# Moving the G product, the turns and one of ScalarE's groups by one place in a cross-network kernel

### What is the reference?

```python
def _cin_layer(X0, Xi, W, b):            # X0: (512, 39, 16); Xi: (512, Fi, 16)
    H = W.shape[0]                       # 128
    F0_, Fi = (X0.shape[1], Xi.shape[1])
    Wr = W.reshape(H, F0_, Fi)
    return jnp.einsum('hjk,bjd,bkd->bhd', Wr, X0, Xi) + b[None, :, None]
...
Xi = X0
for W, b in Ws:                          # three layers
    Xi = _cin_layer(X0, Xi, W, b)
    res.append(Xi.sum(axis=2))
z = jnp.concatenate(res, axis=1)
...
h = jnp.concatenate([z, dense_ctx], axis=1)
h = jnp.maximum(h @ W_top1 + b_top1, 0.0)
h = jnp.maximum(h @ W_top2 + b_top2, 0.0)
y = h @ W_top3
```

### Which lines change?

Four constants change. The G product moves from place 8 to place 9 of each chunk, the x0 turn from 36 to 35, the two turns from 22 and 31 to 23 and 32. The third A of a chunk moves from place 6 to place 5, and the D that was at 5 stands at 6. Counts of A and D stay 4 and 6. On ACT a place is worked through in the order: squares, split of x1, its group, copy of a turn, copy of G, diagonals, copy of x0.

```diff
-GROUPS = "ADDADDADAD"
+GROUPS = "ADDADADDAD"
...
-G_AT = 8
+G_AT = 9
 DIAGONAL_AT = [2, 4, 7, 9, 11, 12, 13, 15]
 X1_AT = 35
-X0_AT = 36
+X0_AT = 35
...
-TURN_AT = [22, 31]
+TURN_AT = [23, 32]
```

### What does the profiler show before the change?

One profiled execution on the slowest core, in us unless ns is written; L12 is line 12 of the kernel. 1 busy time (PEld: TensorE's weight loads), 2 busy tenths in 40 slices (PEclk: granted clock), 3 DMA queues, 4 the chain that ended last, 5 costly groups with the idle time before them and its releaser, 6 DMA issues.

```text
span 729.8 us, 11257 instructions
## 1 busy us (share of the span) xinstructions
PE 666.9 (91%) x3093; PEld 504.1 (69%) x3093; DVE 574.4 (79%) x1727; ACT 498.5 (68%) x1476; POOL 517.3 (71%) x485
## 2 busy tenths in 40 slices
PE   3766999989998999999998999999999999999998
PEld 2445677666776787767776787767777787776865
DVE  2627889978899848998999848998998948888820
ACT  2636677767867748777867748777868648787622
POOL 6775888987888748887888748887856526566630
PEclk9877999999999999999999999999999999999999
DMA  7220000000000000000000000000000200000000
GB/s 247 78 75 4 4 4 3 4 3 4 4 4 2 3 2 4 3 4 3 2 4 3 3 3 4 3 4 3 3 2 0 94 2 1 0 1 2 1 1 0
DMA packets 8776, 10.72 MB, mean 15 GB/s; under 512 B 3792, under 2 KB 7504, under 8 KB 8457
## 3 DMA queue, kind: packets, MB, share of 16 engines
q1 hardware_dynamic: 3593, 8.68, 3.5%
q0 software_dynamic: 5120, 1.32, 2.0%
HBM read 9.99 MB, written 0.00 MB: 14 GB/s over the span
## 4 chain that ended last, share of the span: by engine, by line
PE 58%; POOL 21%; DVE 9%; issue 7%; ACT 5%; DMA 0%; POOLq 0%; SPq 0%; DVEq 0%; ACTq 0%
PE bank L724 13%; PE bank L726 12%; PE bank L725 12%; POOL feat L346 11%; POOL sum_a L355 7%; DVE sum_d L613 6%; PE bank L747 5%; PE bank L739 4%; ACT products L451 4%; PE bank L692 2%; PE bank L699 2%; PE bank L700 2%; POOL sum_half L355 2%; PE bank L706 2%; DVE z_low L581 1%
## 5 line engine op out<-in xcount | busy, mean ns | idle before, releaser
L613 DVE SCALAR_TENSOR_TENSOR sum_d<-bank,x0T,sum_d 128x128 f32<-128x128 f32 x1280 | 347.0, 339 | 22.1 <-PE bank L726 20.7
L451 ACT ACTIVATE products<-bank,x0T 128x128 f32<-128x128 f32 x768 | 222.4, 385 | 145.9 <-PE bank L726 143.7
L724 PE MATMUL bank<-w_high,x_high 128*128 128x512 f32 (+1 forms) x640 | 279.7, 437 | 22.0 <-DVE sum_d L613 19.2
L725 PE MATMUL bank<-w_low,x_high 128*128 128x512 f32 (+1 forms) x640 | 249.4, 390 | 0.0
L726 PE MATMUL bank<-w_high,x_low 128*128 128x512 f32 (+1 forms) x640 | 249.3, 390 | 0.0
L346 POOL DMA_INDIRECT feat<-in_tables,idx x160 | 172.8, 1080 | 34.7 <-issue 20.7
L355 POOL TENSOR_TENSOR sum_a<-products 128x512 f32<-128x512 f32 x64 | 86.4, 1350 | 105.8 <-ACT products L451 105.6
L724 PEld LDWEIGHTS bank<-w_high,x_high 128*128 128x128 f32 x640 | 122.4, 191 | 52.1 <-DVE sum_d L613 16.7
L725 PEld LDWEIGHTS bank<-w_low,x_high 128*128 128x128 f32 x640 | 122.2, 191 | 24.8 <-issue 0.2
L726 PEld LDWEIGHTS bank<-w_high,x_low 128*128 128x128 f32 x640 | 121.5, 190 | 25.3
L613 DVE SCALAR_TENSOR_TENSOR sum_d<-bank,x0T,first_products 128x128 f32<-128x128 f32 x256 | 72.0, 342 | 59.4 <-ACT first_products L451 32.6
(11 more groups left out here) (67 smaller groups left out, 550.2 us busy)
## 6 DMA issues: line engine op xcount, KB each, us to landing
feat<-in_tables,idx POOLq DMA_INDIRECT x160, 2.4
G<-in_w SPq DMA_DIRECT2D x1, 2496.0 KB, 9.4
w_sb<-in_w SPq DMA_DIRECT2D x1, 2496.0 KB, 9.9
feat<-in_wt SPq DMA_DIRECT2D x1, 768.0 KB, 4.6
feat<-in_wt SPq DMA_DIRECT2D x1, 512.0 KB, 6.0
G<-in_w0a SPq DMA_DIRECT2D x1, 448.0 KB, 3.4
G<-in_w0b SPq DMA_DIRECT2D x1, 448.0 KB, 4.1
G<-in_selections SPq DMA_DIRECT2D x1, 438.3 KB, 5.1
```

What stands on the lines that cost most here:

```text
L451: last = nc.scalar.activation(dst[:, at + i * HID:at + (i + 1) * HID], src[:, i * HID:(i + 1) * HID], ACT.Copy, scale=x0_column(t, c, j))
L613: nc.vector.scalar_tensor_tensor(sum_d[:, n % 2, at], src[:, at], x0_column(t, c, j), so_far, ALU.mult, ALU.add).then_inc(d_done, 1)
L724: mm(dst, x1_high[:, t % 2, at], w1_high[:, cols], start=True, stop=False)
L725: mm(dst, x1_high[:, t % 2, at], w1_low[:, cols], start=False, stop=False)
```

### What were the times without the change?

| | before |
|---|---|
| time, median of 3 runs | 730.33 us (729.03 to 731.37) |
| the profiled execution, its own time | 731.59 us |
| its span in the trace | 729.8 us |
| PE busy | 666.9 us (91%) |
| DVE busy | 574.4 us (79%) |
| POOL busy | 517.3 us (71%) |
| ACT busy | 498.5 us (68%) |
| mean granted TensorE clock | 0.979 |

### Faster or slower?

Change in run time: -2.6%.

| | before | after |
|---|---|---|
| time, median of 3 runs | 730.33 us (729.03 to 731.37) | 711.32 us (709.60 to 712.50) |
| ratio after / before | | 0.9738 (95% interval 0.9698 to 0.9779) |
| the profiled execution, its own time | 731.59 us | 709.60 us |
| its span in the trace | 729.8 us | 707.5 us |

What follows compares the result with a forecast made beforehand. The prediction took PE to pace the kernel, with DVE a close second. From 730.3 us it took 18 us freed on PE and added 8 us given back, making 720 us; it named 721 us, 8 in 10 between 713 and 730.

Steps and rivals of the forecast that it cites:

- Where PE is bound and by which waits: Where the change acts, PE paces the kernel, DVE a close second; PE rarely idles, then waiting for a hand-over partner.
- That frees about 18 us on PE: At bank_m hand-overs: x0 copy wait (11.4 us) vanishes, x2T wait loses 5 us, G copy wait 2 us.
- I give back 8 us: Where DVE is busy 39.02 of 40 us, an earlier PE waits for sum_d instead, costing 8 us.
- its tight tiles: About half of the tiles, those with the splits of the next rows, where DVE is nearly always busy.
- the mechanism that the forecast feared: Where DVE is nearly always busy, an earlier PE only fills the ring, then waits for sum_d; 8 us given back.
- The forecast's other side: D groups at 6 and 7, z_low at 8: PE waits 0.3 us more in 64 chunks, about 735 us; slower: 0.10.

### Why was the prediction wrong?

**What set the outcome.** The main cause of the 19 us is that the G product (x2T times the diagonal of x0) no longer starts late. It shares one PSUM bank with the x0 turn, which transposes the next tile's x0, and with the turns of the gathered rows, and it reads x2T from POOL. At place 8 of a chunk it was due 1.6 us after the x0 turn had used the bank, with a ScalarE group of 1.14 us ahead of the copy, and it was due before POOL had finished the last chunk of a tile. Above the regular 0.23 us from one start to the next, PE lost 23.1 us ahead of the G products before and 0.8 us after. Moving the G product from 8 to 9 alone gave 15.1 us (716.21 us beside 731.27 us), moving all places 18.3 us (712.99 us), the whole change 19.0 us.

**Where PE is bound and by which waits: right.** The forecast named the copy of x0 behind a ScalarE group, x2T and the copy of G as the waits that the change removes. After it none of the three has a row left, and pushing the x0 turn to 38 in the changed kernel brought the first back (22.5 us of waits where there had been 11.4 us, and 14.9 us of time).

**"That frees about 18 us on PE": the step that failed.** The forecast summed 11 of 11.4 us of idle time for x0, 5 of 6.7 us for x2T and 2 of 3.1 us for G. Less these 18 us and with 8 us given back it came to 720 us, and named 721 us. By the times from start to start the change freed 29.0 us at these places, 24.9 us ahead of the G product and 4.1 us ahead of the turns, and 28.8 us in a second trace of the changed kernel. With 29 us in place of 18 us and the forecast's own 8 us given back, its sum comes to 709 us; 711.32 us was measured. An estimate of where the 11 us were lost: 3.2 us as all 21.2 us of the rows went and not 18 us; some 5.3 us as a row of idle time understates a late matmul, since the modelled end of the one before reaches 0.16 us past the next regular start (0.81 us of idle time was 0.98 us lost), 33 times; and 2.5 us because the second matmul of a G product starts 0.37 us after the first where the first was late, and 0.27 us where it was not. In the Trainium skill, TensorE: Matmul & The Clock Gate, part 2, says of phase 5, the overlap, that the drain of one matmul runs under the fill of the next, so that in a stream the gap is set by the columns. This trace agrees: the records last 0.39 us and start 0.23 us apart at 512 columns. The page's own figure for that gap is 0.216 us; the trace decides here.

**"I give back 8 us": about right in size, wrong in the wait.** The forecast held that DVE, busy 39.02 us of 40 in one stretch, would make PE wait for sum_d instead. The spans shortened by 22.3 and 19.8 us where 29.0 and 28.8 us were freed, so 6.7 and 9.0 us were given back. That this is near 8 us is in part luck. The row of the wait for sum_d went from 19.2 us to 17.5 us, and to 19.8 us in the second trace. What grew in both traces was the wait for z_low, which DVE makes too (4.1 and 4.0 us by the starts, 0.5 to 4.2 us in its row), and the wait for z, which ScalarE makes (3.5 and 2.8 us, 2.6 us in its row). The matmuls on z_low that start 1.3 us after the one ahead of them, and not 0.23 us, stand in tiles 4, 6, 8 and 10 (counted from 0), which hold splits of the next rows, as the forecast held for its tight tiles. The wait for z comes with the move of the two turns: the kernels with the turns at 23 and 32 have it, 6 times, and those with 22 and 31 do not. As moving the G product alone already cut the wait for its copy from 3.1 to 0.7 us, no gain from moving the turns is shown.

**How much DVE and POOL can take back depends on how a wait goes.** With the x0 turn alone at 35 the gaps ahead of the G product fell by 12.1 us and the time by only 6.6 us: the next G product, still at place 8, waited longer for x2T (7.9 us instead of 6.7 us), and sum_d 22.4 us instead of 19.2 us. With the turn at 38 the gaps rose by 24.7 us and the time by 14.9 us. So the mechanism that the forecast feared is real and took 40 to 45% there. It took 4% when the G product alone was moved (15.8 us of gaps, 15.1 us of time). One might put this down to that move loosening two waits in a row, the one at the end of a tile and the one at place 8 of the next. The letters alone speak against that as the whole reason: they removed the same wait for the copy of x0 as the x0 turn alone did, left most of the other (3.9 of 6.7 us), and turned 13.4 us of gaps into 12.1 us of time. What differs in the traces is DVE's busy time for the same instructions, 563.7 us with the letters alone and 578.2 us with the x0 turn alone. Why it differs is not shown, and no run isolates DVE's share from POOL's. Nor does DVE's idle time in total tell what is taken back: with the x0 turn alone it still waited 40.4 us for PE (45.2 us before), and PE waited longer for sum_d all the same.

**The early tiles: left out.** The forecast drew on rows of the middle. From 130 to 170 us, where POOL issues three gathers in a chunk, the G product waited up to 1.17 us for x2T, and the granted clock halved for 3.4 us during a wait of 1.80 us for sum_d. By the starts of the groups the third tile took 43.3 us before, 38.1 us after and 39.6 us in a second trace of the changed kernel. So 3.7 to 5.2 us of the gain come from that one tile, and some 3 us from the first (55.5 us before, 52.6 and 52.5 us after).

**The letters and the feared slowdown.** The forecast's other side, 0.3 us of waiting in each chunk as D stands at 6 and 7, didn't happen: the letters alone made the kernel 12.1 us faster (719.13 us), by taking the ScalarE group away from the place of the x0 turn (that wait fell from 11.4 to 0.5 us); the wait for sum_d was 20.4 us instead of 19.2 us. On top of the moved places they add nothing measurable (ratios 0.9756 and 0.9754, each to about 0.002).

### What carries over to other kernels?

When one buffer serves several small jobs in turn, count for each pair how many groups PE has to do between them, and what stands in the copying engine's program order ahead of the copy; here one place more for the G product was worth 15.1 us. Size a late matmul by the times from start to start and not by the idle time in a row: here 21.2 us of idle time were 29.0 us between starts. And do not count on a removed wait to pay in full: the same wait, removed in two ways, turned 12.1 us of gaps into 6.6 us of time and 13.4 us into 12.1 us.

### What did the runs show of the hardware that was not expected?

The same DVE subtraction takes very different times. The instructions that write z_low, 96 of them, in the trace of after, duration in ns min/median/max:

```profile
L581 DVE TENSOR_TENSOR z_low<-z,z_high x96: 671/693/2335, 30.0 to 633.1; 128x512 fp32r<-128x512 f32 x96
```

and one of the long ones beside what POOL was doing, with PE waiting behind it:

```profile
300.40 2.15 DVE L581 TENSOR_TENSOR z_low<-z,z_high 128x512 fp32r<-128x512 f32 x1
300.68 1.30 POOL L355 TENSOR_TENSOR sum_a<-sum_a,products 128x512 f32<-128x512 f32 x1
...
302.60 0.50 PE L706 MATMUL bank<-z_low,w_high 128*128 128x512 f32 x1 [0.89 <-DVE z_low L581]
```

The subtraction ends at 302.55, 0.57 us after POOL's addition (301.98), as if it had done most of its 0.69 us of work after it. In the Trainium skill, SBUF — State Buffer, section Who interferes with whom, it is stated that a DVE instruction with two SBUF inputs contends with a GpSimd instruction that reads SBUF, and that the one issued second blocks until the first is done. The lengthening agrees with that; the order of the two starts in these rows doesn't show it, since DVE's record begins 0.28 us earlier. If this is the cause, DVE's busy time holds such blocked time. With the same instructions it was 574.0 us in the changed kernel and 557.1 us with the x0 turn at 38; all instructions that write z_low took 96.6 us in the one and 83.4 us in the other. So 39.02 us of 40 need not mean a full engine. No run here separates the two engines, so how much of the time hangs on it stays open.
